# A transformer layer on one core: later w2 load, ternary work on one engine, two chunks turned by TensorE, y by ScalarE and DMA

**Trace summary.** One profiled execution on the slowest core, in us unless ns is written; L12 is line 12 of the kernel. 1 busy time (PEld: TensorE's weight loads), 2 busy tenths in 40 slices (PEclk: granted clock), 3 DMA queues, 4 the chain that ended last, 5 costly groups with the idle time before them and its releaser, 6 DMA issues.

```text
span 304.2 us, 9516 instructions
## 1 busy us (share of the span) xinstructions
PE 270.7 (89%) x3898; PEld 206.3 (68%) x3898; DVE 247.5 (81%) x490; ACT 211.8 (70%) x364; POOL 143.8 (47%) x151
## 2 busy tenths in 40 slices
PE   8988838994929799999999999999999999975996
PEld 8977727882518685688568856885688568643755
DVE  1878945989559989998999899989997799869483
ACT  5454673987647939993999399939993999193180
POOL 2784852899998636563656355232422111112000
PEclk9999986999977999999999999999999999998999
DMA  7636990899429798967876875837363713421512
GB/s 255 123 69 128 311 253 19 148 163 195 82 58 139 113 135 173 141 112 141 171 135 114 146 170 94 125 70 157 76 129 62 162 40 63 114 38 37 103 34 71
DMA packets 53258, 37.03 MB, mean 122 GB/s; under 512 B 33632, under 2 KB 46176, under 8 KB 52960
## 3 DMA queue, kind: packets, MB, share of 16 engines
q1 hardware_dynamic: 43136, 22.97, 32.8%
q0 software_dynamic: 9216, 12.59, 28.0%
q10 hardware_dynamic: 864, 0.88, 1.0%
HBM read 16.23 MB, written 4.19 MB: 67 GB/s over the span
## 4 chain that ended last, share of the span: by engine, by line
PE 31%; DVE 26%; issue 15%; POOL 12%; ACT 8%; DMA 5%; SPq 2%; DVEq 0%; ACTq 0%; POOLq 0%
PE ps L967 30%; DVE row_max L479 4%; POOL hid L306 4%; DMA hid<-in_rows 3%; DVE w L587 3%; DVE prob_t L489 3%; DVE shifted L483 2%; POOL act L352 2%; ACT k_x L825 2%; DMA w<-in_wv 2%; DVE stats L453 2%; DVE hid L447 2%; ACT L854 2%; POOL t L355 2%; DVE n L428 1%
## 5 line engine op out<-in xcount | busy, mean ns | idle before, releaser
L967 PE MATMUL ps<-t,w 128*128 128x256 bf16 x512 | 61.3, 277 | 3.1 <-DVE w L591 3.0
L967 PE MATMUL ps<-n_t,t 128*128 128x512 f16 x256 | 58.9, 380 | 3.5 <-DMA n_t<-n_parts 3.5
L825 ACT ACTIVATE k_x<-ps,cols_sb,k_down 128x256 f32<-128x256 f32 x124 | 59.7, 568 | 2.3 <-PE ps L967 2.3
L306 POOL DMA_INDIRECT hid<-in_table,idx_sb x32 | 53.0, 1657 | 16.5 <-DMA hid<-in_rows 8.8
L967 PEld LDWEIGHTS ps<-t,w 128*128 128x128 f16 x512 | 50.2, 99 | 11.4 <-DVE w L591 4.0
L854 ACT ACTIVATE act<-ps,cols_sb 128x512 f32<-128x512 f32 x64 | 40.5, 704 | 9.1 <-PE ps L967 9.1
L591 DVE TENSOR_TENSOR w<-act,w 128x512 f16<-128x512 f32 x64 | 42.9, 682 | 2.6 <-ACT w L862 1.5
L967 PEld LDWEIGHTS ps<-n_t,t 128*128 128x128 bf16 x256 | 24.3, 98 | 30.1 <-DMA n_t<-n_parts 4.0
L967 PE MATMUL ps<-n_t,w_hi 128*128 128x256 f16 x256 | 39.3, 277 | 0.4 <-DVE n_t L435 0.3
L322 POOL TENSOR_SCALAR var<-mom 128x2 f32<-128x2 f32 x16 | 5.5, 341 | 67.6 <-DVE mom L459 67.6
L338 POOL DMA_DIRECT2D hid<-in_rows x16 | 17.0, 1060 | 39.4 <-DVE n L467 39.4
(11 more groups left out here) (89 smaller groups left out, 501.3 us busy)
## 6 DMA issues: line engine op xcount, KB each, us to landing
v_x<-v_sb SPq DMA_DIRECT2D x64, 68.0 KB, 3.4
hid<-in_rows SPq DMA_DIRECT2D x16, 256.0 KB, 4.6
hid<-bo_all POOLq DMA_DIRECT2D x16, 256.0 KB, 6.7
hid<-in_rows POOLq DMA_DIRECT2D x16, 256.0 KB, 4.6
out<-y SPq DMA_DIRECT2D x14, 256.0 KB, 2.5
w<-in_w SPq DMA_DIRECT2D x2, 1024.0 KB, 11.1
n_t<-n_parts SPq DMA_TRANSPOSE x56, 2.7
hid<-in_table,idx_sb POOLq DMA_INDIRECT x32, 4.8
```

The source lines that it names most:

```text
L306: nc.gpsimd.indirect_dma_start(hid[:, tile(c, t)], None, table, bass.IndirectOffsetOnAxis(ap=idx_sb[:, c * T + t:c * T + t + 1], axis=0), ...
L825: last = nc.scalar.activation(k_x[:, c % 2, g, h, :], ps[:, BANK_K, g * CT:(g + 1) * CT], ACT.Identity, bias=cols_sb[:, col:col + 1], scal ...
L967: return nc.tensor.matmul(o, l, r, start=start, stop=stop)
```

**Timings so far.**

| | before |
|---|---|
| median of 3 runs | 303.39 us |
| the profiled execution | 306.05 us |
| its span | 304.2 us |
| TensorE busy (matmul) | 270.7 us, 89% |
| VectorE busy | 247.5 us, 81% |
| ScalarE busy | 211.8 us, 70% |
| GpSimd busy | 143.8 us, 47% |
| TensorE busy in 40 to 60 us | 13.92 of 20 us, granted clock 0.83 |
| TensorE busy in 75 to 90 us | 9.66 of 15 us, granted clock 0.93 |
| TensorE busy in 150 to 170 us | 19.41 of 20 us, granted clock 1.00 |

**Task.**

```python
h = take(W_tok, x) + b_tok                       # x: (16, 256) indices
n = layernorm(h)
q, k, v = split(n @ in_proj.T + in_bias)         # per head: 16 wide
h = h + softmax(q @ k.T * 16**-0.5) @ v @ out_proj.T + out_bias
n = layernorm(h)
t(w) = clip(round(w / mean(abs(w))), -1, 1)      # ternary weights
h = h + gelu(n @ t(W1).T + b1) @ t(W2).T + b2    # W1: 1024 x 256, W2: 256 x 1024
```

**Patch.**

- The load of w2 is issued after the copies that place V of chunk 1, not before them.
- All eight ternary pieces are made by VectorE; ScalarE takes the signs of w2 in stage 3.
- The second norm of chunks 0 and 1 is transposed by TensorE, with the high part taken by ScalarE and the low part by VectorE out of PSUM; the DMA transposes start with chunk 2.
- For all blocks but the last two, ScalarE copies the down products into y, a DMA of GpSimd's queue adds y to hid, and hid is stored. VectorE did the sum before.
- The mask products of the scores are two 128 wide ones in place of eight 32 wide ones.
- In the last stage VectorE normalises chunk 14 earlier and makes the parts of block 6 earlier, and two casts of block 6 go to ScalarE.
- The idle products of stages 0 to 2 are dropped.
- Attention output of chunks 0 to 2 goes to another PSUM bank (7), and the first up products wait for the residual of chunk 2 only from f = 3 on.

```diff
@@ sync
-                sp.wait_ge(n2lo_ready, c + 1)
+                sp.wait_ge(n2lo_ready, c - 1)
...
+                if m < LAST - 1:
+                    sp.wait_ge(y_added[p], 16 * (m + 1))
+                    sp.dma_start(out_v[c], hid[:, chunk(c)].rearrange("p (t e) -> p t e", t=T))\
+                        .then_inc(y_stored[p], 16)
+                    return
...
             prefill(5)
-            sp.dma_start(w12[:, 1, :], w2).then_inc(wff_landed[1], 16)
-            prefill(6)
             for s in range(NC):
...
                 if live(s + 1):
                     values_placed(s + 1)
+                if s == 0:
+                    sp.dma_start(w12[:, 1, :], w2).then_inc(wff_landed[1], 16)
+                    prefill(6)
...
-                if live(s - 1):
+                if s >= 3:
                     n2_turned(s - 1)
@@ gpsimd
-            ternary_down()
...
+            def add_down(m, p):
+                c = 2 * m + p
+                pool.wait_ge(y_ready, c + 1)
+                pool.wait_ge(b2_added[c % 4], 16 * (c // 4 + 1))
+                nc.gpsimd.dma_start(hid[:, chunk(c)], y[:, p].rearrange("p t e -> p (t e)"), accum_op=ALU.add)\
+                    .then_inc(y_added[p], 16)
@@ vector
+            def low_turned2(c):
+                dve.wait_ge(n2t_hi, c + 1)
+                nc.vector.tensor_tensor(n2_t[:, KT:2 * KT, ring(c):ring(c) + CT],
+                                        ps[:, BANK_FF, :].rearrange("p (k n) -> p k n", k=KT),
+                                        n2_t[:, 0:KT, ring(c):ring(c) + CT], ALU.subtract).then_inc(n2t_lo, 1)
...
             for s in range(3, NC):
-                if s == NC - 1:
-                    finish(down_block(s - 1), 0)
-                    finish(down_block(s - 1), 1)
                 softmax_top(s)
                 if s == 3:
                     residual(s - 1)
+                    ternary(4)
...
-                elif s < NC - 1:
-                    finish(down_block(s - 1), 0)
-                    finish(down_block(s - 1), 1)
+                else:
+                    normalise2(s - 1)
                 turn_probs(s)
                 if s == 3:
...
+                    ternary(5)
...
+                elif s == 3:
+                    ternary(6)
                 low_context(s)
                 if s == 3:
+                    ternary(7)
                     normalise2(s - 1)
...
+                    if s == NC - 1:
+                        parts(m, 2)
@@ scalar
+            def down_copied(m, p):
+                act_e.wait_ge(down_done, 2 * m + p + 1)
+                if m >= 1:
+                    act_e.wait_ge(y_added[p], 16 * m)
+                nc.scalar.activation(y[:, p], ps[:, BANK_UP + T * p:BANK_UP + T * p + T, 0:E], ACT.Copy)\
+                    .then_inc(y_ready, 1)
...
+                    if s == 3:
+                        signs(1)
                     exponentials(s)
...
+                    if live(s + 1):
+                        keys(s + 1, 1)
                     if s == 3:
                         high_part2(s - 1)
-                    if live(s + 1):
-                        keys(s + 1, 1)
...
+                        if s == NC - 1 and f == FB - 1:
+                            high_part(m, 2)
+                            high_part(m, 3)
@@ tensor
-                    for g in range(G):
-                        mm(ps[32 * g:32 * g + 32, r, 0:SW], ml_bf[64 * r:64 * r + 64, :], mr_bf[64 * r:64 * r + 64, :],
-                           True, False)
+                    mm(ps[:, r, 0:SW], ml_bf[64 * r:64 * r + 64, :], mr_bf[64 * r:64 * r + 64, :], True, False)
...
+                if m == 0 and f == 3:
+                    pe.wait_ge(h1_ready, 3)
...
+            def turn_second(c):
+                pe.wait_ge(n2_ready, c + 1)
...
+                for k in range(KT):
+                    for t in range(T):
+                        last = nc.tensor.transpose(ps[:, BANK_FF, k * CT + t * P:k * CT + (t + 1) * P],
+                                                   n2[:, t, k * P:(k + 1) * P], id_sb[:])
+                last.then_inc(n2t_done, 1)
...
                 scores(s)
+                if 2 <= s <= 3:
+                    turn_second(s - 2)
...
-                    idle(4)
                     contexts(s)
                     values(s + 1)
-                    idle((2, 8, 8)[s])
```

More of the change, by code:

```diff
@@ L84, in build @@
         id_sb = sb("id_sb", [P, P])
-        ml_sb = sb("ml_sb", [P, 32])
+        ml_sb = sb("ml_sb", [P, P])
         mr_sb = sb("mr_sb", [P, SW])
-        ml_bf = sb("ml_bf", [P, 32], BF16)
+        ml_bf = sb("ml_bf", [P, P], BF16)
         mr_bf = sb("mr_bf", [P, SW], BF16)
@@ L141, in build @@
         vx_landed = [sem(f"vx_landed{i}") for i in range(2)]
+        y_added = [sem(f"y_added{i}") for i in range(2)]
         y_stored = [sem(f"y_stored{i}") for i in range(2)]
@@ L150, in build @@
                              "bv_rep_ready", "bvo_done", "bo_ready"))
-        (abs_ready, abs_total, limit_ready, sign_ready, tern_ready, large_ready, tern2_ready) = (
-            sem(n) for n in ("abs_ready", "abs_total", "limit_ready", "sign_ready", "tern_ready", "large_ready",
-                             "tern2_ready"))
+        (abs_ready, abs_total, limit_ready, sign_ready, tern_ready) = (
+            sem(n) for n in ("abs_ready", "abs_total", "limit_ready", "sign_ready", "tern_ready"))
         (stats1_done, moments1, var1_ready, rstd1_ready, n1_ready, n1hi_ready, n1lo_ready) = (
@@ L160, in build @@
         (n1t_done, n1t_hi, n1t_lo) = (sem(n) for n in ("n1t_done", "n1t_hi", "n1t_lo"))
+        (n2t_done, n2t_hi, n2t_lo) = (sem(n) for n in ("n2t_done", "n2t_hi", "n2t_lo"))
         (k_done, q_done, v_done, kx_ready, kx_first, qs_ready, vs_ready) = (
@@ L194, in bank_out @@
         def bank_out(c):
-            return BANK_UP if c < 3 else BANK_Q
+            return BANK_FF + 1 if c < 3 else BANK_Q
         def bank_v(c):
@@ L213, in build, with cast_on_dve, casts_ahead @@
         LAST = NB - 1
+        def cast_on_dve(m):
+            return 2 if m == LAST - 1 else ON_ACT
+        def casts_ahead(m):
+            return sum(cast_on_dve(i) for i in range(m))
         block = ctx.enter_context(nc.Block())
@@ L267, in store @@
             def store(m, p):
-                sp.wait_ge(y_ready, 2 * m + p + 1)
-                sp.dma_start(out_v[2 * m + p], y[:, p]).then_inc(y_stored[p], 16)
+                c = 2 * m + p
[4 more added lines that the diff above has]
+                    return
+                sp.wait_ge(y_ready, c + 1)
+                sp.dma_start(out_v[c], y[:, p]).then_inc(y_stored[p], 16)
             sp.wait_ge(gathered[2], 16 * T)
@@ L393, in _ @@
                     add_down_bias(s - 1)
+                if down_block(s - 1) is not None:
+                    add_down(down_block(s - 1), 0)
+                    add_down(down_block(s - 1), 1)
                 if live(s + 6):
@@ L463, in normalise2 @@
                 dve.wait_ge(rstd2_ready, c + 1)
-                if c >= 1:
-                    dve.wait_ge(n2hi_ready, c)
+                if 1 <= c <= 2:
+                    dve.wait_ge(n2t_done, c)
+                if c >= 3:
+                    dve.wait_ge(n2hi_ready, c - 2)
                 for t in range(T):
@@ L471, in low_part2 @@
             def low_part2(c):
-                dve.wait_ge(n2hi_ready, c + 1)
+                dve.wait_ge(n2hi_ready, c - 1)
                 nc.vector.tensor_tensor(n2_parts[:, :, 1, :], n2[:], n2_parts[:, :, 0, :], ALU.subtract)\
                     .then_inc(n2lo_ready, 1)
+            def low_turned2(c):
[3 more added lines that the diff above has]
+                                        n2_t[:, 0:KT, ring(c):ring(c) + CT], ALU.subtract).then_inc(n2t_lo, 1)
             def softmax_top(c):
@@ L518, in ternary @@
                 if at == 0:
-                    dve.wait_ge(sign_ready, 1)
+                    dve.wait_ge(sign_ready, w + 1)
                 nc.vector.scalar_tensor_tensor(part, sizes[:, w, at:at + PIECE], limit[:, w:w + 1], part,
@@ L577, in parts @@
                 n = m * FB + f + 1
-                if f < ON_ACT:
+                if f < cast_on_dve(m):
                     dve.wait_ge(gelu_done, n)
@@ L582, in parts @@
                     if m == 0 and f == 0:
-                        dve.wait_ge(tern_ready, N_PIECES // 2)
-                        dve.wait_ge(tern2_ready, N_PIECES // 2)
+                        dve.wait_ge(tern_ready, N_PIECES)
                         dve.wait_ge(w_lo_ready, 4)
@@ L587, in parts @@
                     nc.vector.tensor_copy(act_hi[:, f, :], act[:, f, :]).then_inc(hi_cast, 1)
-                    dve.wait_ge(hi_cast, m * ON_ACT + f + 1)
+                    dve.wait_ge(hi_cast, casts_ahead(m) + f + 1)
                 else:
-                    dve.wait_ge(hi_copied, m * (FB - ON_ACT) + f - ON_ACT + 1)
+                    dve.wait_ge(hi_copied, m * FB - casts_ahead(m) + f - cast_on_dve(m) + 1)
```

(53 more changed lines are left out.)

**Forecast.** TensorE was taken to set the pace from the fourth stage on, with gains where it waits. 4.5 + 2 + 4 + 2.5 - 1.5 = 11.5 us took 303.4 to 292 us, range 286 to 299.

**After the run.** Run time went down by 1.4%.

The changed kernel takes 299.49 us in the median of 4 executions (297.28 to 300.76), the kernel before 303.75 us beside it; the ratio is 0.9861, with a 95% interval from 0.9815 to 0.9907. In 9 more executions it took 299.94 us, ratio 0.9874 (0.9831 to 0.9917). So it is faster by 4 us, not by the 11.5 us that were predicted, and 299.5 lies half a microsecond outside the range of 286 to 299.

A forecast was written before the change was run, and what follows sets the result against it.

The forecast's parts named there:

- w2 behind the copies of V: TensorE's 6.0 us wait for the second copies of V, queued behind both feed-forward weights, shrinks: 4.5 us gained.
- case for a slower kernel: Half clock in first three stages (+6 us), late w2 (+4 us), delayed up products, gains halved: 307 us; chance slower 0.04.
- Ternary work off GpSimd: GpSimd's ternary work holds back the next rstd; VectorE idles 6.48 us, late keys cost TensorE 5.59 us: 4 us gained.
- VectorE stays the limit: Where GpSimd's ternary work moves, VectorE does four more pieces, 2.7 us, and still sets the limit; gain kept to 4 us.
- Two chunks turned by TensorE: TensorE's 3.0 us wait for transposed n_t of chunks 0 and 1 gives way to its own transposes, two evictions: 2 us.
- The end: Near the end, y additions (1.25 us) leave VectorE and casts on ScalarE shorten waits like TensorE's 2.38 us: 2.5 us.
- The clock: First stages lose their idle products, and more of the stretch after the long wait may run slowly: 1.5 us lost.
- The steady stages: From the fourth stage TensorE is full (19.41 of 20 us), so relieving VectorE and widening mask products buys little.
- The base of the sum: The whole kernel's starting time of 303.4 us, from which the summed 11.5 us was taken to reach 292 us.

**Why the prediction was wrong.**

The direction was right and the size was not: the sum gave 11.5 us, measured were 4 us. The main cause is that the two largest terms were far too large as parts of the whole. The later load of w2 was taken as 4.5 us: put alone into the kernel before it gave 303.04 us against 303.75, and undone in the changed kernel it left 299.56 us against 299.94. The ternary work taken off GpSimd was taken as 4 us and is worth 1.2 us (301.09 us with it put back). Both did remove the waits that the prediction names. In their place came gathers and magnitudes of w2 that the later load delays, and TensorE's half clock behind the waits that were left or new. The number for the second: with idle products filling TensorE's waits in stages 1 to 4, and nothing else altered, the changed kernel went from 299.94 to 296.88 us, at a granted clock of 0.994 to 1.0 in place of 0.965 to 0.983.

- **w2 behind the copies of V, taken as 4.5 us: the step that failed most.** The wait for V did fall, from 6.0 to 2.6 us, but the time did not follow (ratio 0.9994, 0.9956 to 1.0033, for this part alone). The 1 MB of w2 now travels beside the gathers of chunk 5. They took 6.6 to 7.6 us to land in the three traces with w2 early and 8.8 to 10.2 us in those of the changed kernel and of the one with w2 moved alone; VectorE's statistics waited for them for 1.3 and 2.5 us in the two profiles of the changed kernel and 3.2 us with w2 moved alone, and not at all with w2 early. With the clock held the move is worth 1.7 us by the medians and 0.8 us in stages 1 to 4 of the traces. The prediction had taken 1.5 us off the wait for DMA traffic, the gathers included, but only as a delay of V; it did not ask what waits for the gathers. The later w2 also makes its magnitudes late, for which TensorE now waits 0.46 and 2.26 us in those two profiles; the prediction had named this, but only in its case for a slower kernel. How the lost gain divides between the two is not shown, since no run moved either alone.
- **Ternary work off GpSimd, taken as 4 us: right in mechanism, worth 1.2 us.** With that work put back on GpSimd the kernel took 301.09 us, stage 3 was 3 us longer, and VectorE waited 5.04 us for the rstd. So the wait was read rightly, and so was the remark that VectorE stays the limit: in stage 3 of the changed kernel it never waits for more than 0.6 us. What was missed is that one of VectorE's new pieces, 0.7 us, stands before prob_t: TensorE's wait for it is 3.89 us, and 2.12 us with the work on GpSimd. The clock then falls, and the 16 up products behind take 5.08 us in place of 3.63. With the clock held, stage 3 is 18.4 us, 4.1 us under the 22.6 us with GpSimd. That is the predicted size, but the comparison is not an even one, as the kernel with GpSimd had its own slow stretch at the end of that stage. At an equal clock of 0.983 the two kernels are some 2.4 us apart, so part of the difference between 4 and 1.2 us is the clock's chance and part stays open.
- **Two chunks turned by TensorE, taken as 2 us: not isolated.** Its wait of 3.0 us is gone. Comparing traces only, stage 3 with GpSimd still doing the ternary work is 22.6 us, and 24.2 us in the kernel before with w2 moved; the 1.6 us between them belong to this part, the earlier keys of ScalarE and the later wait for the residual together. No run tells them apart. Against it, the transposes and their evictions are new work in stages 2 and 3.
- **The end, taken as 2.5 us: about 1 us.** From the last row_max to the end, the traces of the two kernels with the old end have 40.9 and 40.6 us, and six of the seven with the new one 39.5 to 39.9 us (the seventh has 41.7 us, with a last DMA transpose of 5.1 us in place of 3.0). The additions of 1.25 us did leave; the longest wait for the parts, which the moved casts were to shorten, only went from 2.38 to 1.91 us, so it is the second part of this term that was sized too large.
- **The clock, taken as a loss of 1.5 us: right in kind, too small by the traces.** The filled waits give back 3.1 us, but not all of that is a loss by the change, since the kernel before has slow stretches too (two of them, behind its waits of 6.0 and 5.6 us). An estimate of the difference: TensorE's busy time in 20 to 110 us, times what the granted clock lacked from 1, is 4.1 us in the profile before and 7.6 and 7.0 us in the two profiles after, so 3 us more. It rests on one trace of the kernel before; the granted clock over whole executions is the same in both, 0.974 and 0.973 on average. The loss was also misplaced: it was tied to the dropped idle products of stages 0 to 2, and in the first profile after, slow stretches stood behind the waits of stages 3 and 4 as well, where the kernel before had no idle products to drop. Not every such wait brings one: the same wait of 2.50 us was followed by 32 products in 5.33 us in one trace and in 3.67 us in two others. The Trainium skill, in "TensorE: Matmul & The Clock Gate", Part 1, says that TensorE has two clocks, that the slow one is the default, and that the point at which it changes varies from run to run; it says the last of the start of a kernel, and these traces show such a variation in the middle of one. In its section "HAM oscillation" the page of the Trainium skill warns that waits between bursts of products bring the slow clock back; the runs with and without filled waits agree.
- **The steady stages, taken as unchanged: nearly right.** Ten of them take 153.3 to 153.4 us with the change and 152.8 to 152.9 us without. The y path by ScalarE and DMA and the wide mask products bought nothing there, where TensorE is busy 19.6 of 20 us.
- **The base of the sum.** The durations came from an execution of 306.05 us and were taken from a median of 303.4 us. That execution stood 2.7 us over the median. Where it lost them isn't shown; its waits for V and for the keys were not unusual, as other traces have 5.9 and 5.5 us for them. The profile after is of an execution of 298.64 us, under its median; the two spans differ by 7.5 us, the medians by 4.3 us. So whoever compares the two traces alone sees 3 us of gain that the medians do not have.

The prediction's strongest case for a slower kernel had named the half clock, a true mechanism. It did not turn the result, because the kernel before loses to the clock as well: its trace also has a granted clock of 0.83 in 40 to 60 us. How much time that costs it was not measured, since no run filled its waits.

**What to carry to other kernels.**

When a wait of TensorE is shortened but not closed, count the slow clock behind it as part of its price, and test that price by filling the wait with idle products of a measured length; products that are too long cost more than the clock (301.9 against 296.9 us here, and 299.9 with none). When a large load is moved, list the transfers that it will run beside in its new place, not only those that it leaves. And before durations are summed from one trace, compare that execution's own time with the median, above all in a kernel whose clock varies from run to run.

**What the runs showed of the hardware.**

- An idle product (128x128, float32) stands as two entries in the profile and takes 0.235 us: 20 took 4.71 us. I had taken an entry of 0.12 us for a product.
- The clock accounts for a part of the scatter of this kernel: executions of the changed kernel at a granted clock of 0.983 took 297.1 to 297.7 us, those at 0.966 took 299.9 to 301.4 us. A part stays with the clock held: with the waits overfilled, 10 executions lay between 301.0 and 303.5 us at 0.994 or 1.0.
- Two indirect gathers of 128 rows each landed in 7.8 to 10.2 us where a load of 1 MB and the rows behind it were issued beside them, and in 6.6 to 7.6 us where that load had gone 9 us earlier.
- Pairs of chunks in which eight narrow mask products became two wide ones did not get shorter: two steady stages took 30.67 us before (row_max at 110.44 and 141.11) and 30.75 us after (103.77 and 134.52).
